# A gated cross-attention and expert layer: the filler products between the attention's steps are taken out

**Profiler page.** One profiled execution on the slowest core, in us unless ns is written; L12 is line 12 of the kernel. 1 busy time (PEld: TensorE's weight loads), 2 busy tenths in 40 slices (PEclk: granted clock), 3 DMA queues, 4 the chain that ended last, 5 costly groups with the idle time before them and its releaser, 6 DMA issues.

```text
span 681.3 us, 15401 instructions
## 1 busy us (share of the span) xinstructions
PE 518.7 (76%) x5882; PEld 400.0 (59%) x5882; DVE 414.8 (61%) x1137; ACT 255.2 (37%) x459; POOL 140.4 (21%) x119
## 2 busy tenths in 40 slices
PE   6788888798898988988889885820797879778900
PEld 3577667586675865867758664720465656555700
DVE  3742674756747647567475676760379887897412
ACT  1156435435344354453543532420243434333500
POOL 2051000000000000000000003836035565445054
PEclk9689999999999898998999987555699999998965
DMA  8910000000000000000000000002332455222035
GB/s 248 399 44 1 2 1 0 0 0 0 0 0 0 0 0 0 0 0 0 0 0 0 0 0 2 0 30 95 131 104 104 149 177 177 90 98 82 24 105 164
DMA packets 26186, 37.95 MB, mean 56 GB/s; under 512 B 1763, under 2 KB 22602, under 8 KB 25911
## 3 DMA queue, kind: packets, MB, share of 16 engines
q1 hardware_dynamic: 23792, 32.80, 14.4%
q0 software_dynamic: 1536, 4.20, 1.9%
q10 hardware_dynamic: 839, 0.70, 0.4%
HBM read 27.20 MB, written 10.49 MB: 55 GB/s over the span
## 4 chain that ended last, share of the span: by engine, by line
PE 56%; DVE 23%; issue 12%; DMA 3%; ACT 2%; POOL 2%; DVEq 1%; SPq 0%; POOLq 0%; ACTq 0%
PE S L860 19%; PE X L860 8%; PE S L1098 7%; PE S L1086 6%; PE X L993 5%; DVE qT L823 3%; DVE VB L807 3%; DVE rlo L662 3%; DVE msk L660 3%; DVE partsT L688 2%; PE S L919 2%; DMA x<-x_dram 2%; PE S L1023 2%; POOL qT L464 2%; PE X L976 2%
## 5 line engine op out<-in xcount | busy, mean ns | idle before, releaser
L521 ACT ACTIVATE r<-S 128x512 bf16<-128x512 f32 (+1 forms) x224 | 147.7, 701 | 172.9 <-PE S L860 172.0
L441 POOL TENSOR_TENSOR KB<-w,scale 128x512 f16<-128x512 f32 x32 | 43.6, 1391 | 433.0 <-issue 364.0
L1098 PE MATMUL S<-r,qT 128*128 128x256 f16 x384 | 76.0, 279 | 26.5 <-DVE qT L823 25.8
L555 ACT ACTIVATE qT<-S,b1e 128x384 f16<-128x384 f32 x64 | 37.2, 581 | 131.4 <-PE S L1086 131.4
L823 DVE TENSOR_TENSOR qT<-hT,qT 128x384 f16<-128x384 f32 x64 | 55.1, 861 | 40.9 <-ACT hT L557 40.7
L993 PE MATMUL X<-negb,identb 128*128 128x384 bf16 x360 | 74.7, 336 | 0.0
L1098 PEld LDWEIGHTS S<-r,qT 128*128 128x128 f16 x384 | 38.2, 100 | 44.5 <-DVE qT L823 33.0
L660 DVE TENSOR_SCALAR msk<-r 128x512 bf16<-128x512 bf16 (+1 forms) x160 | 50.7, 317 | 11.9 <-ACT r L521 11.9
L860 PE MATMUL S<-partsT,nega 128*128 128x128 bf16 x640 | 46.5, 219 | 14.9 <-DVE partsT L688 14.9
L860 PE MATMUL X<-indb,r 128*128 128x16 bf16 x1120 | 56.6, 171 | 0.0
L1098 PE MATMUL S<-w2l,qT 128*128 128x256 f16 x192 | 53.6, 279 | 0.0
(11 more groups left out here) (156 smaller groups left out, 901.8 us busy)
## 6 DMA issues: line engine op xcount, KB each, us to landing
w<-w_dram SPq DMA_DIRECT2D x16, 1024.0 KB, 8.7
dispatch_rows<-x SPq DMA_DIRECT2D x2, 1536.0 KB, 15.2
bufr<-dispatch_rows SPq DMA_DIRECT2D x8, 384.0 KB, 6.8
expert_rows<-eo SPq DMA_DIRECT2D x8, 384.0 KB, 3.0
x<-x_dram SPq DMA_DIRECT2D x4, 512.0 KB, 10.8
out_dram<-x SPq DMA_DIRECT2D x4, 512.0 KB, 3.3
b2b<-b_dram SPq DMA_DIRECT2D x8, 128.0 KB, 7.5
cst<-cst_dram SPq DMA_DIRECT2D x1, 288.5 KB, 2.8
```

Of the source, the lines that this page charges most:

```text
L441: nc.gpsimd.tensor_tensor(high[:, s, q], full[:, s, q], scale[:], ALU.mult).then_inc(s_wh, 1)
L521: nc.scalar.activation(out[:, s, a * P:b * P], S[s][:, a * P:b * P], ACT.Relu).then_inc(q.relu[s], 1)
L555: nc.scalar.activation(hh[:, f, :], bank, ACT.Gelu, bias=b1e[:, s, f:f + 1], scale=1 / WS)
L1098: last = mm(S[1][:, 512 * t:512 * t + D], h[:, f, t * P:(t + 1) * P], w2_part(w, s, f), start=f == 0 and n == 0, stop=f == FT - 1 and n == 2)
```

**Old kernel.**

| what | before |
|---|---|
| median of 3 runs | 681.39 us (677.35 to 684.42) |
| profiled execution, its span | 681.3 us |
| TensorE products, busy | 518.7 us (76%), 5882 instructions |
| VectorE, busy | 414.8 us (61%) |
| ScalarE, busy | 255.2 us (37%) |
| GpSimd, busy | 140.4 us (21%) |
| filler products (line 993) | 360 of 128x384, 74.7 us busy, 336 ns mean |
| chain that ended last | PE 56%, DVE 23%, issue 12% |
| of it, the fillers' line | 5% |

**Computes.**

```python
def sparsemax(x):
    x = x - jnp.max(x, axis=-1, keepdims=True)
    zs = -jnp.sort(-x, axis=-1)
    rho = jnp.arange(1, L + 1, dtype=x.dtype)
    cssv = jnp.cumsum(zs, axis=-1) - 1.0
    support = zs > cssv / rho
    k = jnp.maximum(jnp.sum(support, axis=-1, keepdims=True), 1)
    tau = jnp.take_along_axis(cssv, k - 1, axis=-1) / k.astype(x.dtype)
    return jnp.clip(x - tau, 0.0)
...
scores = jnp.einsum('bhqd,bhkd->bhqk', qh, kh) * HEAD_DIM ** (-0.5)
out = jnp.einsum('bhqk,bhkd->bhqd', sparsemax(scores), vh)
x = x + jnp.tanh(g_xattn[0]) * (out @ Wo + bo)            # q from layernorm(x), k and v from the context
x = x + jnp.tanh(g_ffn[0]) * moe(layernorm(x))            # 8 experts, top 1, capacity 384, 256 -> 1024 -> 256
```

**Patch.**

`WARM` and `keep_warm` are removed, with the two calls in each step: 5 products ahead of the first stream's `turn`, 4 ahead of the second's, in steps 1 to 5 of every block (9 x 5 x 8 = 360 products). Nothing else is different.

```diff
-WARM = (5, 4)
...
-                def keep_warm(s, k, n):
-
-
-                    if q.general or k == 0:
-                        return
-                    for _ in range(n):
-                        mm(X[s][:, 128:512], identb[:], negb[:, 0:512 - 128], start=True, stop=True)
-
...
                     def step(k):
                         sums(i, 0, k)
-                        keep_warm(1, k, WARM[0])
                         turn(i, 0, k)
                         if q.fine(k):
                             sums(i, 1, k, (0,))
...
                         else:
                             sums(i, 1, k)
                             move(i, 0, k)
-                        keep_warm(0, k, WARM[1])
                         turn(i, 1, k)
                         move(i, 1, k)
                     q.loop(pe, step)
```

**Effect.** The edit cost 4.5% of the run time.

| what | before | after |
|---|---|---|
| median | 681.24 us (4 runs, 677.35 to 684.42) | 711.94 us (4 runs, 710.77 to 712.90) |
| ratio after/before | | 1.0447, 95% interval 1.0400 to 1.0494 |
| span of the profiled execution | 681.3 us | 710.6 us |
| mean granted clock over the span | 0.896 | 0.741 |
| TensorE products, busy | 518.7 us, 5882 | 503.3 us, 5522 |

What follows compares the result with a forecast made beforehand. The prediction took the attention steps as a serial relay between TensorE, VectorE and ScalarE, with TensorE's clock falling without fillers. Its terms, 25 + 5 - 5 - 3 = +22 us, gave 703 us, range 683 to 735 us.

Steps and rivals of the forecast that it cites:

- Why the clock would fall: Attention steps: without fillers all 40 become about as thin as a stretch busy 1.14 of 2.00 us, followed by clock 0.50.
- The fillers' direct cost: Four fillers ahead of the second stream's transpose: removal gains about 0.2 us in 3 coarse steps of 8 blocks, 5 us.
- the first half step's fillers are hidden: First half of a step: the reciprocal chain hides the fillers, so no gain was counted there.
- What a low step costs: Ten products moving the scores: 1.25 us for 0.73, twice a step, about 1.04 us a step if both in chain.
- both moves lie wholly in the chain: Both score moves of a step: each adds its full 0.52 us, the condition for about 1.04 us a step.
- How many steps run low: Attention steps: 60% of 40 run low, dense products between blocks restoring the clock; 24 x 1.04 = 25 us.
- What lies behind the steps: Dense stretches between the blocks' steps: they often begin at the low clock, an estimated 5 us more.
- 25 - 5 - 3: Attention steps: 25 us for low clock, less 5 direct filler cost, less 3 for fillers no longer run at low clock.
- The strongest other way: Attention: remaining products keep clock 1.00, only 5 and 3 us gains remain, about 673 us; faster by over 1% given 0.10.

**Why the prediction held, and what in it was mis-sized.**

The forecast was 703 us in a range of 683 to 735; 711.94 us was measured, 30.7 us slower. The main cause is the one named: without the fillers TensorE's granted clock falls to 0.50 by the second of the six steps of every block and stays there until the dense products behind the steps. Between 100 and 400 us of the span its mean went from 0.98 to 0.68. Fillers of 16 columns in place of 384, as many and in the same places, left it at 0.66 and the kernel at 718.44 us; with all of the full width, but the second half step's four moved behind the transpose, it held at 0.99 and the kernel at 680.80 us (679.38 for the kernel before, measured beside both). So it is not having 360 products in these places that prevents the loss, but their width; and those four need not stand ahead of the transpose.

- **Why the clock would fall.** The forecast took it from a stretch in which TensorE was busy for 1.14 of 2.00 us, with the low clock soon after: all steps would become about as thin. Without the fillers they did: from 161 to 163 us, shortly before a fall, it was busy for 1.11 us. But so thin a stretch does not bring the fall by itself. In the kernel with four fillers of each step moved, TensorE was busy for 0.81 us between 268 and 270 us, and the clock stayed at 1.00. The direction was reasoned; what exactly makes the clock fall no run here shows.
- **The fillers' direct cost.** It was put at 0.2 us in each of 24 coarse half steps, 5 us, since VectorE's copy was held to wait for the end of the mask. Where it is paid it is 0.30 us: at the full clock, with only the four fillers ahead of the second transpose gone, a coarse step took 4.47 us in place of 4.77. VectorE's copy starts 0.21 us after the start of the mask's 0.29, not after its end. But the third coarse step of a block gained nothing: there the second stream's move waited for VectorE, and came 3.08 us after the first stream's transpose with these fillers and without. So it is 0.30 us in 16 half steps, 4.8 us. The forecast's 5 us is right because two errors cancel, which is luck. That the first half step's fillers are hidden held: at the full clock the first stream's transpose starts 0.76 us after the end of the sums, with five fillers between them and with none.
- **What a low step costs.** 1.04 us a step was expected from two moves of 0.52 us each, both wholly in the chain of waits. A coarse step at 0.50 takes 5.30 us against 4.47 at 1.00 without the fillers in the chain, 0.83 us; from step 4 to 5 it is 7.82 against 7.15 us, 0.67. The step that failed is that both moves lie wholly in the chain. The second stream's copy stands behind the first stream's mask on VectorE, and that mask waits only for what ScalarE makes of the first four products of the first stream's move. The chain of the changed kernel has 0.45 us for these four, where that of the kernel before has 0.25, and 1.25 us in place of 0.73 for the ten of the second stream's move:

```profile
264.85 0.33 PE X L859 x6
265.17 0.45 PE S L859 x4
...
265.65 0.61 ACT r L520
266.28 0.29 DVE msk L659
...
266.76 1.25 PE S L859 x10
268.01 0.53 PE X L859 x20
```

and before, four products of a first stream's move:

```profile
211.11 0.25 PE S L860 x4
```

- **How many steps run low.** 60% was the estimate. From step 2 on all of them do, in every block, and step 1 in part: the clock reads 0.50 without a break. This error and the one on a step's cost are opposite. Net of the fillers' direct cost, the steps up to the first transpose of step 5 lost 2.12 us a block, 17 us in all, and the last half step behind it 0.85 us more in each of eight (from that transpose to the first product with the values it took 5.42 us in place of 4.57). That is 24 us; the forecast had 17 us for all steps (25 - 5 - 3), which is 7 us too little.
- **What lies behind the steps.** For its size this term was mis-sized most: 5 us were forecast for dense stretches that begin low. The 320 products with the values alone lost 49.0 - 37.5 = 11.5 us over the eight blocks, 1.44 us in each. With fillers in the two fine steps alone these products took 37.5 us again and the kernel 691.51 us, which shows that this loss is real and hangs on the clock at the end of the steps.
- **The sum.** The stretch from step 5's first transpose to the next block lost 19.90 - 17.55 = 2.35 us, seven times, 16.5 us. With the 17 us in the steps up to it this gives 33.5 us, as the 33.6 us between the first and the last transpose; the span grew by 29.3, for what lies ahead of the attention was 3.7 us and what lies behind it 0.6 us shorter in the profiled execution.
- **The strongest other way**, that the remaining products hold the clock at 1.00 and the time ends near 673 us, did not happen in any block. It is half true of the kernel with the five fillers of the first half step: three of its first seven blocks took 44.2 us, as long as before, but the others 45.6 to 47.7, and it took 686.46 us.

The traces show the granted clock at 1.00 or 0.50, intermediate figures being means of stretches that hold both. The Trainium skill ("TensorE: Matmul & The Clock Gate", section "What's actually happening") says that the clock is gated to one of two rates, 1.2 or 2.4 GHz, by how busy the engine has been. The two levels agree with these traces.

**What to carry to other kernels.**

In a relay of short steps between engines, products that nobody reads can be worth more than they cost: here 360 of them bought 30.7 us net. Before such a filler is taken out, or put in, read the granted clock by stretches beside the timeline, and look at what follows the stretch too: about half of the loss came in the last half step and in the dense products behind it, which began at the low clock. A filler costs only where the engine would otherwise have gone on, so compare its end with the wait that ends last; but a filler moved to another gap is free only if that gap is long enough in every step.

**What the runs showed of the hardware.**

The clock fell without any long idle time. In the block of the changed kernel that enters its steps at 156.9 us, the products idled at most 0.76 us at a stretch before the granted clock fell near 164 us, and in the 9 us ahead of the fall no block had a longer idle time:

```profile
161.84 0.22 PE L975 MATMUL X<-identb,parts 128*16 128x128 bf16 x1 [0.76 <-DVE parts L676]
...
164.32 1.17 PE L859 MATMUL S<-partsT,nega 128*128 128x128 bf16 x10 [0.39 <-DVE partsT L687]
```

The ten products of 164.32 already take 1.17 us in place of 0.73. The Trainium skill ("TensorE: Matmul & The Clock Gate", section "A second HAM failure mode: psum-queue depth-cycling") tells of a kernel that cycles through banks of PSUM, where frequent short idle times between groups of products made the clock swing between its two levels. By that the traces here agree: the clock swings once a block, with idle times of 0.76 us and less ahead of the fall.

The busy share of the profile did not show the fall coming: a stretch of the changed kernel at 0.50 (264 to 270 us) has 4.83 us of products in 6, and one at 1.00 (258 to 264 us) of the kernel with four fillers moved behind the transpose has 4.15. Products of 16 columns are listed as busy for some 0.17 us each, half as long as the fillers of 384 columns (0.33). And of the products that do run, not all slow down alike: the 20 narrow ones of a sum took 0.53 us at 0.50 in the chain and 0.49 at 1.00, the ten 128-column ones of a move 1.25 and 0.73.
